# Self-attention with six position-row buffers, eight skewed-row buffers and content scores ten slots behind position scores

## The diff under test

`ub` gets 6 buffers and `bd` 8, in place of 4 each, `LAG` is 10 in place of 8, and the waits follow the new numbers.

```diff
-        ub = sb("ub", [P, 4, UW], fp32)
-        bd = sb("bd", [P, 4, L], fp32)
+        NU, NB = 6, TPB
+        ub = sb("ub", [P, NU, UW], fp32)
+        bd = sb("bd", [P, NB, L], fp32)
...
-        s_rd = [sem(f"s_rd{i}") for i in range(4)]
+        s_rd = [sem(f"s_rd{i}") for i in range(NB)]
...
-        LAG = 8
+        LAG = 10
...
                 def write(g):
                     sp.wait_ge(s_ub, g + 1)
                     if g >= TPB:
-                        sp.wait_ge(s_rd[g % 4], (g - TPB) // 4 * 16 + 16)
-                    sp.dma_start(ring[g % TPB, :, :], ub[:, g % 4, :]).then_inc(s_wr[g % TPB], 16)
+                        sp.wait_ge(s_rd[g % TPB], g // TPB * 16)
+                    sp.dma_start(ring[g % TPB, :, :], ub[:, g % NU, :]).then_inc(s_wr[g % TPB], 16)
 
                 def read(g):
                     sp.wait_ge(s_wr[g % TPB], (g // TPB + 1) * 16)
-                    if g >= 4:
-                        sp.wait_ge(s_sc, g - 3)
+                    if g >= NB:
+                        sp.wait_ge(s_sc, g - NB + 1)
...
                 def keep_rows(g):
                     act.wait_ge(s_u, g + 1)
-                    if g >= 4:
-                        act.wait_ge(s_wr[(g - 4) % TPB], ((g - 4) // TPB + 1) * 16)
+                    if g >= NU:
+                        act.wait_ge(s_wr[(g - NU) % TPB], ((g - NU) // TPB + 1) * 16)
...
                 def total(g):
                     dve.wait_ge(s_ac, g + 1)
-                    dve.wait_ge(s_rd[g % 4], (g // 4 + 1) * 16)
+                    dve.wait_ge(s_rd[g % NB], (g // NB + 1) * 16)
```

More of the change, by code:

```diff
@@ L463, in write @@
                     if g >= TPB:
-                        sp.wait_ge(s_rd[g % 4], (g - TPB) // 4 * 16 + 16)
-                    sp.dma_start(ring[g % TPB, :, :], ub[:, g % 4, :]).then_inc(s_wr[g % TPB], 16)
+                        sp.wait_ge(s_rd[g % TPB], g // TPB * 16)
+                    sp.dma_start(ring[g % TPB, :, :], ub[:, g % NU, :]).then_inc(s_wr[g % TPB], 16)
                 def read(g):
                     sp.wait_ge(s_wr[g % TPB], (g // TPB + 1) * 16)
-                    if g >= 4:
-                        sp.wait_ge(s_sc, g - 3)
+                    if g >= NB:
+                        sp.wait_ge(s_sc, g - NB + 1)
                     skew = ring[g % TPB, :, :].rearrange("p w -> (p w)")[P - 1:P - 1 + P * (UW - 1)]
-                    sp.dma_start(bd[:, g % 4, :],
-                                 skew.rearrange("(p w) -> p w", p=P)[:, 0:L]).then_inc(s_rd[g % 4], 16)
+                    sp.dma_start(bd[:, g % NB, :],
+                                 skew.rearrange("(p w) -> p w", p=P)[:, 0:L]).then_inc(s_rd[g % NB], 16)
                 for s in range(NG + READ):
@@ L573, in keep_rows @@
                     act.wait_ge(s_u, g + 1)
-                    if g >= 4:
-                        act.wait_ge(s_wr[(g - 4) % TPB], ((g - 4) // TPB + 1) * 16)
-                    nc.scalar.activation(ub[:, g % 4, :].rearrange("p (c n) -> p c n", c=3),
+                    if g >= NU:
+                        act.wait_ge(s_wr[(g - NU) % TPB], ((g - NU) // TPB + 1) * 16)
+                    nc.scalar.activation(ub[:, g % NU, :].rearrange("p (c n) -> p c n", c=3),
                                          pu[:, :, 0:UB], ACT.Copy).then_inc(s_ub, 1)
@@ L605, in total @@
                     dve.wait_ge(s_ac, g + 1)
-                    dve.wait_ge(s_rd[g % 4], (g // 4 + 1) * 16)
+                    dve.wait_ge(s_rd[g % NB], (g // NB + 1) * 16)
                     if g >= 4:
                         dve.wait_ge(s_tr, g * 2 - 6)
-                    nc.vector.tensor_tensor_reduce(out=sc[:, g % 4, :], in0=pa[:, :], in1=bd[:, g % 4, :],
+                    nc.vector.tensor_tensor_reduce(out=sc[:, g % 4, :], in0=pa[:, :], in1=bd[:, g % NB, :],
                                                    scale=1.0, scalar=3e38, op0=ALU.add, op1=ALU.min,
```

## The computation

```python
q = (w @ Wq.T).reshape(B, Lq, H, d_head).transpose(0, 2, 1, 3)
k = (w @ Wk.T).reshape(B, Lq, H, d_head).transpose(0, 2, 1, 3)
v = (w @ Wv.T).reshape(B, Lq, H, d_head).transpose(0, 2, 1, 3)
rp = (r @ Wr.T).reshape(2 * Lq - 1, H, d_head).transpose(1, 0, 2)
AC = jnp.einsum('bhid,bhjd->bhij', q + u_bias[None, :, None, :], k)
BD = jnp.einsum('bhid,hjd->bhij', q + v_bias[None, :, None, :], rp)
BD = _rel_shift(BD)
attn = jax.nn.softmax((AC + BD) * scale, axis=-1)
out = jnp.einsum('bhij,bhjd->bhid', attn, v)
```

## Where the time went without the edit

| what | value |
|---|---|
| time, median of 3 runs | 2464.99 us (2459.3 to 2468.24) |
| profiled execution, its time | 2460.11 us |
| its span in the profile | 2458.3 us |
| PE / DVE / ACT / POOL busy | 85% / 76% / 65% / 20% of the span |
| TensorE's granted clock, mean | 0.943 of full speed |
| DMA, mean over the span | 713.57 MB at 290 GB/s |
| write `ring<-ub`, issue to landing | 10.6 us median, 512 of them |
| read `bd<-ring`, issue to landing | 9.4 us median, 512 of them |

### Its profile

One profiled execution on the slowest core, in us unless ns is written; L12 is line 12 of the kernel. 1 busy time (PEld: TensorE's weight loads), 2 busy tenths in 40 slices (PEclk: granted clock), 3 DMA queues, 4 the chain that ended last, 5 costly groups with the idle time before them and its releaser, 6 DMA issues. The chain is left out here.

```text
span 2458.3 us, 57165 instructions
## 1 busy us (share of the span) xinstructions
PE 2096.0 (85%) x20980; PEld 1656.8 (67%) x20980; DVE 1872.0 (76%) x3583; ACT 1589.2 (65%) x2307; POOL 502.0 (20%) x820
## 2 busy tenths in 40 slices
PE   6968888888888888888888888899668999779993
PEld 3646666666666666666766666677455777779993
DVE  5538888888888888888888888889777777464564
ACT  2447777777777777777777777778244666434551
POOL 1022111212111112121121111111102000655135
PEclk8969999999999999999999999999788999599996
DMA  7789999999999999999999999999103000315454
GB/s 268 280 286 385 396 393 397 389 394 395 396 395 378 391 391 387 397 389 385 389 390 391 393 396 397 392 387 398 35 15 160 2 0 0 91 67 177 140 155 142
DMA packets 233839, 713.57 MB, mean 290 GB/s; under 512 B 34427, under 2 KB 71791, under 8 KB 232559
## 3 DMA queue, kind: packets, MB, share of 16 engines
q1 hardware_dynamic: 207471, 649.25, 69.7%
q0 software_dynamic: 26112, 60.87, 7.4%
HBM read 345.61 MB, written 364.38 MB: 289 GB/s over the span
## 5 line engine op out<-in xcount | busy, mean ns | idle before, releaser
L576 ACT ACTIVATE ub<-pu 128x1152 f32<-128x1152 f32 x512 | 579.8, 1132 | 368.7 <-DMA ring<-ub 302.0
L609 DVE CUSTOM_DVE_ANT_0 sc<-pa,bd 128x1024 f32<-128x1024 f32 x512 | 625.5, 1222 | 172.1 <-PE pa L495 165.7
L602 DVE COPY pt<-pp 128x512 f32<-128x512 f32 x1024 | 660.0, 685 | 42.8 <-PE pp L533 26.8
L569 ACT ACTIVATE sc<-sc,mn 128x1024 f32<-128x1024 f32 x512 | 589.2, 1151 | 9.9 <-DVE mn L609 1.2
L533 PE MATMUL pp<-ident_sb,sc 128*128 128x128 f32 x4096 | 571.8, 284 | 0.9 <-ACT sc L569 0.9
L533 PEld LDWEIGHTS pp<-ident_sb,sc 128*128 128x128 f32 x4096 | 448.6, 143 | 104.8 <-issue 103.4
L491 PE MATMUL pu<-rp,qv 48*128 48x384 f32 (+2 forms) x1920 | 430.8, 342 | 22.5 <-DMA qv<-qsplit 11.4
L552 PE MATMUL po<-pt,vh 128*32 128x128 f32 x8192 | 334.2, 281 | 101.7 <-DVE pt L602 97.1
L495 PE MATMUL pa<-kk,qu 48*128 48x512 f32 x1024 | 378.0, 449 | 0.0
L552 PEld LDWEIGHTS po<-pt,vh 128*32 128x32 f32 x8192 | 194.5, 110 | 221.2 <-DVE pt L602 193.2
L491 PEld LDWEIGHTS pu<-rp,qv 48*128 48x128 f32 x1920 | 291.7, 189 | 41.3 <-ACT ub L576 13.5
(11 more groups left out here) (209 smaller groups left out, 2698.5 us busy)
## 6 DMA issues: line engine op xcount, KB each, us to landing
ring<-ub SPq DMA_DIRECT2D x512, 576.0 KB, 10.6
bd<-ring SPq DMA_DIRECT2D x512, 512.0 KB, 9.4
qsplit<-parts SPq DMA_DIRECT2D x48, 512.0 KB, 3.9
qv<-qsplit POOLq DMA_DIRECT2D x192, 64.0 KB, 5.7
kk<-qsplit POOLq DMA_DIRECT2D x192, 64.0 KB, 5.9
qu<-qsplit POOLq DMA_DIRECT2D x192, 64.0 KB, 5.5
xsort<-zeros SPq DMA_DIRECT2D x16, 624.0 KB, 6.9
sorted_x<-xsort SPq DMA_DIRECT2D x78, 128.0 KB, 2.5
```

The source lines that it names most:

```text
L569: nc.scalar.activation(sc[:, g % 4, :], sc[:, g % 4, :], ACT.Exp, scale=-1.0, bias=mn[:, g % 4:g % 4 + 1]).then_inc(s_exp, 1)
L576: nc.scalar.activation(ub[:, g % 4, :].rearrange("p (c n) -> p c n", c=3), pu[:, :, 0:UB], ACT.Copy).then_inc(s_ub, 1)
L602: nc.vector.tensor_copy(pt[:, g % 2, c * 512:(c + 1) * 512], pp[:, c, :]).then_inc(s_pt, 1)
L609: nc.vector.tensor_tensor_reduce(out=sc[:, g % 4, :], in0=pa[:, :], in1=bd[:, g % 4, :], scale=1.0, scalar=3e38, op0=ALU.add, op1=ALU.min, ...
```

## A guess before measuring

The prediction took DMA transfers to bound the self-attention; 5.5 us for two more slots at the end, less a few from steadier issue, made about +1 us on 2465: 2466 us, range 2436 to 2480.

## Measured

Change in run time: +0.75%.

The changed kernel takes 2480.72 us (median of 5 runs, 2479.91 to 2486.3) where the kernel before takes 2464.99 us (2455.73 to 2469.61): 1.0075 of its time, 95% interval 1.0048 to 1.0103. It is slower by 15.7 us. The profiled execution took 2486.3 us, 26.2 us more than the profiled one of before. It was the slowest of the five, and the one of before lay under its median, so what the two profiles show beside each other is some 10 us more than the medians differ by.

A forecast was written before the change was run, and what follows sets the result against it.

The forecast's parts named there:

- The transfers set the pace, and not an engine: Self-attention: a slot's 1.19 MB takes 3.05 us at 389 GB/s, against 2.70 us busy for PE and 2.59 for DVE.
- The two waits that go: Self-attention: waits of 0.63 us (copy) and 2.07 us (read) a slot only let slower DMA engines hold back faster ones.
- Two slots more cost 5.5 us: End of the self-attention: the last total trails the last copy by 2.75 us a slot; two slots add 5.5 us.
- The bytes stay the same: Self-attention: with bytes unchanged and DMA engines never short of work, removing the two waits gains nothing.
- The way to a slower time: Self-attention: more reads under way beside writes lower 389 to 384 GB/s, 20 us, 2490 us in all; chance slower 0.22.
- Steadier issue may give back a few us: Self-attention: steadier issue returns a few of the 5.5 us, as 407 GB/s near the end leaves a little room.

## Review

### Why the prediction was wrong, and where it was right

The forecast was no change, 2466 us within 2436 to 2480; the time is 2480.72 us, 0.7 us above that range and clearly slower.

**Main cause.** The larger distance between position scores and content scores holds the key loads back. They wait for the content scores of the first tile of the pair before, which now come two slots later, so GpSimd sends one load, waits about 5 us (246.8 us in 48 pairs) and then sends the rest nearly together. The skewed rows' traffic fills the DMA engines all the time (share 1.03), and with the loads at these moments the same bytes need more time: 386 GB/s instead of 391 from 400 to 1600 us, and 3.107 us a tile instead of 3.066, in profiled executions that lie 26 us apart. Shown both ways: with a third buffer for keys and content queries, so that nothing waits, the changed kernel takes 2467.84 us and is 3.9 us above the kernel before instead of 15.7, so 11.8 us come back; with that wait alone put into the kernel before, at its four buffers and distance 8, it takes 2491.08 us, 27 us more (1.0101, 1.0071 to 1.0131). That it works by longer packets is less firm. A read of the skewed rows beside four or more packets of loads lasts 213 ns in the changed kernel and 202 with free key loads, but over all its reads the two differ by 0.6 ns, and with what the loads and the writes differ by that makes about 0.017 us of the 0.027 us a tile between their profiled executions.

**"The transfers set the pace, and not an engine": right.** The DMA share is 1.02 to 1.03 from 400 to 1600 us in every kernel here, while TensorE, the busiest engine, is busy 1051 of these 1200 us in the changed kernel. The rates of the profiled executions are 391 GB/s for 2460 us, 386 for 2486, 384 for 2490 and 379 for 2510; as the bytes are the same, that is the time told another way and no proof by itself.

**The two waits that go, the copy's for an earlier write and the read's for a free buffer, "look large", but are worth nothing: right.** From 400 to 1600 us the copy's wait for a landing was 244.7 us and is 260.0; the read's wait of 805.7 us for a free buffer became one of 813.1 us for its own write. With the larger buffers, the larger distance and free key loads the ratio is 1.0013 (0.9997 to 1.0029). The buffers brought nothing.

**"Two slots more cost 5.5 us", at the end: right.** From the last copy to the last total it is 27.2 us instead of 22.0, so 5.2.

**"The bytes stay the same", so the rate stays: this step failed.** The bytes did stay; when the loads go out did not. The loads are 72 of 1160 KB a tile, and the forecast counted them by bytes alone. It took the distance for a matter of the tail, and did not follow it into every wait that counts content scores; one of them is GpSimd's. The term for the loads' timing stood at zero in the sum; it measured 11.8 us.

**The way to a slower time was named with its size, but with the wrong reason.** The forecast had a fall from 389 to 384 GB/s as the strongest way to be slower, by more reads under way. The rate of the profiled execution fell about as far, from 391 to 386. But a write took 12.0 us to land in the changed kernel and 11.9 in the one with free key loads, which gave 11.8 us back; and with the wait alone put into the kernel before it took 10.6 us, as in the kernel before, at 384 GB/s. How many transfers are under way did not decide. That its rate came near was luck.

**"Steadier issue may give back a few us": not seen.** The changed kernel with free key loads is 3.9 us above the kernel before, where the two slots at the end are 5.2; the difference is within what the runs scatter.

**What stays open.** Held back, the keys cost 27 us at four buffers (by the interval 17 to 32), but 11.8 us at the larger ones. In the second case the loads' packets are in flight for more of the time (0.378 against 0.338), which fits, but no run isolates it. The larger buffers at distance 8 take 1.0034 (1.0018 to 1.0050) of the kernel before, and in their trace 94% of the totals start within 0.2 us of the landing of their own read, against 5% before and 7% in the changed kernel: there the larger distance is needed, though what that costs was not isolated. The granted clock is no rival for the main cause, as it was 0.98 from 400 to 1600 us in the changed kernel and 0.97 in the faster one with free key loads. And it is not the burst alone: a pattern of 1, 1, 2, 2, 2, 1 loads in a pair's slots cost 15 to 17 us against 2, 2, 2, 2, 1, with keys late or with queries late, while the old pattern one slot later cost nothing that could be told (1.0010, 0.9992 to 1.0028). So how much of the changed kernel's loss is the burst and how much the later place of the loads is not known.

### What to carry to other kernels

Before you change the distance between two stages of a pipeline, list every wait that counts the stage you move, also on the queues that only load: a wait that was met in time by design may turn into one that stops a queue and lets it go in a burst. With the DMA engines full, more buffers bought nothing here, but the timing of small loads did change the time. Give such loads a buffer more rather than a wait, don't let them go out all at once, and time the pattern that you choose: even one or two to a slot cost 15 to 17 us in one order and nothing in another. The read's wait of 2 us a tile only held back a full queue and was worth nothing when it went: look at the DMA share beside such a wait.

### What the runs showed of the hardware

With the DMA engines full, nine loads of 64 KB for eight tiles, 6% of the bytes, changed the time of the kernel by 46 us by nothing but the moment of their issue: 2510.26 us with all nine issued together against 2464.18 us with two in a slot.

The packets show where. With no load in flight, a 4 KB packet that reads the skewed rows into `bd` took 168 to 171 ns in nine of the ten kernels; beside four or more packets of loads it took 197 ns in the kernel before, 213 in the changed one and 235 in the single burst. The load's own packets went from 176 ns in the kernel before to 210 in the burst. The packets of the writes, from the core's memory to DRAM, get longer beside loads too, but less: 181 ns with none in flight, 196 beside four or more in the kernel before and 201 in the burst. Over all of them they stayed at 181 to 184 ns.

A load here writes 16 partitions. The Trainium skill, in "SBUF — State Buffer", section "Door 1: The DMA port swizzle", gives partitions 0 to 15 four of the sixteen ports by which DMA reaches the memory, so that such a load and the reads into `bd` would meet at a few ports. It fits that packets beside loads got longer, but no run here changed the partitions or the ports, so the cause isn't shown, and the open question on the patterns is not answered by it.

The sixteen engines do not keep step. From the first to the last of their completions of one write it was 4.5 us on average in the kernel before and 6.4 us in the changed one (390 and 384 tiles from 400 to 1600 us, from the times of the semaphore's steps in the trace). With the larger buffers the engines drift further apart, and neither spread decides the time: 4.2 us in the kernel with the keys held back, which is slower than both, and 6.5 us in the changed kernel with free key loads, which is faster than the changed one.
